# Moving 20 of 64 basis mixes from the preparation of a graph-network kernel into its first three passes

### Which function is being tuned?

```python
x = layernorm(x + gcn(x, edge_index, edge_weight, W1, b1, W2, b2))       # 10000 nodes, 5000 edges
x = layernorm(x + rgcn(x, edge_index, edge_type, basis1, att1, ..., basis2, att2, ...))
x = layernorm(x + attention(x, edge_index, W_qkv, b_qkv, W_ff, b_ff))
x = layernorm(x + sage(x, edge_index, W_l, W_r, b))

def rgcn_gate_layer(x, row, col, edge_type, basis, att, gate_w, root, bias):
    w = jnp.einsum('rb,bio->rio', att, basis)          # basis: 30 x 512 x 512 fp32, att: 2 x 30
    x_j = x[col]
    msgs = [sigmoid(x_j @ gate_w[r, :, 0])[:, None] * x_j @ w[r] for r in range(2)]
    msg = jnp.where((edge_type == 0)[:, None], msgs[0], msgs[1])
    return segment_sum(msg, row, num_segments=x.shape[0]) + x @ root + bias
# the rgcn runs this twice (basis1, then basis2)
```

### What was edited?

Preparation mixes chunks 0 to 43: twelve ahead of the lookup loop, ten in it (one every fourth step), one in each of the next 14 tiles, then one in four. Chunks 44 to 63 are mixed in the second block, one every eighth step over the 158 or so steps of E1, N2 and E2. Each is loaded in four transfers into space of the `rows` tile, multiplied in spare banks of PSUM and kept in space of the score rows. SyncE, TensorE and ScalarE take these steps in unrolled passes instead of loops. N3's gate loads and the loads of the second mixed set now stand at N3 and wait until the last chunk is mixed and stored. The stores and the broadcast of the sorted ids in preparation also come two and four tiles later.

```diff
--- before.py
+++ after.py
@@ -15,7 +15,11 @@
 NO_ROW = 1 << 20
-MIX_D, MIX_PLACE = 5, 10
+MIX_D, MIX_S, MIX_PLACE, MIX_ORDER = 5, 10, 12, 14
+QUARTERS, CHUNK = 4, 2048
+CHUNKS = DM // QUARTERS * DM // CHUNK
+MIXES, PREP_MIXES = 2 * CHUNKS, 44
+LATER_EVERY = 8
 WIDE = S_TILES * 128 + 4
...
@@ -166,8 +167,9 @@
             if c < ET // 2:
-                return MIX_PLACE + c + 1
-            return min(2 * CHUNKS, MIX_PLACE + ET // 2 + (2 * (c + 1 - ET // 2) + 2) // 3)
+                return MIX_PLACE + c // 2 + 1
+            beside = min(c + 1 - ET // 2, MIX_ORDER)
+            return min(PREP_MIXES, MIX_PLACE + ET // 4 + beside + (c + 1 - ET // 2 - beside) // 4)
@@ -406,7 +408,7 @@
-            tiles(3)
+            tiles(7)
             dve.wait_ge(flags_loaded, 32)
...
@@ -472,7 +474,7 @@
             for slot in range(2):
-                act.wait_ge(mix_stored[slot], 64 * (2 * CHUNKS // 4))
+                act.wait_ge(mix_stored[slot], 64 * (PREP_MIXES // 4))
@@ -499,13 +501,16 @@
-            def spread_ids():
+            def store_ids():
                 pool.wait_ge(dve_steps, mark["transposed"])
                 for d in "DS":
                     pool.dma_start(seg_dram[d][1:].rearrange("(h l) -> h l", l=128), idsT[d][0:tag[d].tiles, :])\
                         .then_inc(stored, 16)
                     pool.dma_start(seg_dram[d][0:1].rearrange("(a n) -> a n", a=1), minus7[:, :]).then_inc(stored, 16)
+
+            def spread_ids():
+
                 pool.wait_ge(stored, 4 * 16)
@@ -521,7 +526,9 @@
                 store_h(c - 4)
-                if c == tiles_at["transposed"] + 2:
+                if c == tiles_at["transposed"] + 4:
+                    store_ids()
+                if c == tiles_at["transposed"] + 6:
                     spread_ids()
@@ -595,7 +602,7 @@
             count("S")
-            for k in range(MIX_D, MIX_PLACE):
+            for k in range(MIX_D, MIX_S):
                 mix(k)
@@ -603,6 +610,7 @@
+            mix(MIX_S)
             pe.wait_ge(dve_steps, mark["node tables"])
@@ -625,14 +633,15 @@
+            mix(MIX_S + 1)
             pe.wait_ge(dve_steps, mark["node columns"])
             for t in range(ET):
                 look_up(t)
                 count_on(t)
                 if t % 2 == 0:
                     tile(t // 2)
-                else:
-                    mix(MIX_PLACE + t // 2)
+                elif t % 4 == 1:
+                    mix(MIX_PLACE + t // 4)
@@ -672,7 +681,7 @@
             view = [basis[layer].rearrange("b (s i) o -> (b s) (i o)", s=QUARTERS) for layer in range(2)]
-            for k in range(2 * CHUNKS):
+            for k in range(PREP_MIXES):
                 if k >= 2:
@@ -835,7 +844,10 @@
         prod = sb("prod", [128, DM])
-        srow = sb("srow", [HEADS, D_TILES * 128])
+        score_room = sb("score_room", [128, D_TILES * 128])
+        srow = score_room[0:HEADS, :]
+        mixed = score_room[:, 0:4 * 512].rearrange("p (s c n) -> p s c n", s=2, c=2)
+        bases = rows[0:BASES * QUARTERS, 2:4, :, :]
         scores = sb("scores", [128, 2, HEADS])
...
@@ -971,11 +986,61 @@
+        LATER = MIXES - PREP_MIXES
+        STEPS_BEFORE = {"E1": 0, "N2": D_TILES, "E2": D_TILES + NODE_STEPS}
+
+
+        def later_due(p, step):
+
+            at = STEPS_BEFORE[p] + step.c
+            return at // LATER_EVERY if at % LATER_EVERY == 0 and at // LATER_EVERY < LATER else None
+
+        def load_bases(sp, m):
+
+            if m >= 2:
+                sp.wait_ge(later_mixed, m - 1)
+            q = (PREP_MIXES + m) % CHUNKS
+            rows_of = par.basis[1].rearrange("b (s i) o -> (b s) (i o)", s=QUARTERS)
+            for j in range(4):
+                at = q * CHUNK + j * 512
+                sp.dma_start(bases[:, m % 2, j, :], rows_of[:, at:at + 512]).then_inc(bases_in[m % 2], 16)
+
+        def mix(pe, m):
+
+            pe.wait_ge(bases_in[m % 2], 64 * (m // 2 + 1))
+            if m >= 2:
+                pe.wait_ge(later_copied, m - 1)
+            for j in range(4):
+                last = nc.tensor.matmul(pM[32 * j:32 * j + 32, 2 + m % 2, :], P.factors[:, 1, :], bases[:, m % 2, j, :],
+                                        start=True, stop=True)
+            last.then_inc(later_mixed, 1)
+
+        def keep_mix(act, m):
+
+            slot, c = m // 2 % 2, m % 2
+            if c == 0 and m >= 4:
+                act.wait_ge(later_stored[slot], 64 * (m // 4))
+            act.wait_ge(later_mixed, m + 1)
+            nc.scalar.activation(mixed[:, slot, c, :], pM[:, 2 + m % 2, :], ACT.Copy).then_inc(later_copied, 1)
+            if c == 1:
+                act.wait_ge(later_copied, m + 1)
+                q = (PREP_MIXES + m) % CHUNKS // 2
+                view = X.mixed[1].rearrange("m (q c j n) -> m q c j n", c=2, j=4, n=512)
+                for j in range(4):
+                    to = view[:, q:q + 1, :, j, :].rearrange("m a c n -> m (a c) n")
+                    act.dma_start(to, mixed[32 * j:32 * j + RELATIONS * QUARTERS, slot, :, :]).then_inc(later_stored[slot], 16)
+
         def load_weights(sp, p):
             at = NAMES.index(p)
             upto = min(len(WEIGHTS), 2 + sum(NAMES.index(w[0]) <= at for w in WEIGHTS))
             done = 0 if not at else min(len(WEIGHTS), 2 + sum(NAMES.index(w[0]) < at for w in WEIGHTS))
+            if p in ("N2", "E2"):
+                upto = min(upto, 4)
+            if p == "N3":
+                done = 4
+                for slot in range(2):
+                    sp.wait_ge(later_stored[slot], 64 * len(range(2 * slot + 1, LATER, 4)))
             for n in range(done, upto):
@@ -1028,8 +1093,10 @@
                 edge = p[0] == "E"
-                if p in ("E1", "E3"):
-                    reader = "E3" if p == "E1" else "E4"
+                if p == "N3":
+                    sp.wait_ge(later_mixed, LATER)
+                if p in ("N3", "E3"):
+                    reader = "E3" if p == "N3" else "E4"
                     if p == "E3":
@@ -1088,12 +1155,20 @@
                         pipelined(sp, n, (0, load), (RESIDUAL[p], load_residual), (STORE_LAG[p], store))
+                elif p in ("E1", "E2"):
+                    def load_due(step, p=p):
+                        if later_due(p, step) is not None:
+                            load_bases(sp, later_due(p, step))
+                    unrolled(n, (0, load_due), (0, store))
                 elif p == "N2":
+                    def load_due(step, p=p):
+                        if later_due(p, step) is not None:
+                            load_bases(sp, later_due(p, step))
                     sp.wait_ge(consts_loaded, 6 * 16)
                     for table in (X.a1, X.x1):
                         for m in range(2):
                             sp.dma_start(table[N + 128 * m:N + 128 * (m + 1), :], b2[:, :]).then_inc(spare_filled, 16)
-                    pipelined(sp, n, (0, load), (STORE_LAG[p], store))
+                    unrolled(n, (0, load), (0, load_due), (STORE_LAG[p], store))
                 elif p in SCATTERED:
@@ -1338,8 +1413,16 @@
-                if p in ("E1", "E2"):
-                    pipelined(pe, n, (0, turn), (1, turn_back))
+                def mix_due(step, p=p):
+                    if later_due(p, step) is not None:
+                        mix(pe, later_due(p, step))
+
+                if p == "E1":
+                    unrolled(n, (0, turn), (1, turn_back), (7, mix_due))
+                    for c in range(NODE_STEPS):
+                        mix_due(Step(c), "N2")
+                elif p == "E2":
+                    unrolled(n, (0, turn), (1, turn_back), (7, mix_due))
                 elif p == "E5":
@@ -1348,6 +1431,7 @@
                     pe.wait_ge(consts_loaded, 6 * 16)
+                    pe.wait_ge(later_copied, LATER)
                     for m in range(2):
@@ -1485,10 +1569,14 @@
                     wait(act, AGG_USED[qa].through(qa))
+                def keep_due(step, p=p):
+                    if later_due(p, step) is not None:
+                        keep_mix(act, later_due(p, step))
+
                 if p in ("E1", "E2"):
-                    pipelined(act, n, (0, scale_edge), (2, copy_out))
+                    unrolled(n, (0, scale_edge), (2, copy_out), (8, keep_due))
                 elif p == "N2":
-                    pipelined(act, n, (0, prefill))
+                    unrolled(n, (0, prefill), (8, keep_due))
                 elif p == "N3":
...
```

More of the change, by code:

```diff
@@ L139, in prepare @@
         ps_xT, ps_h = bank("ps_xT"), bank("ps_h")
-        QUARTERS = 4
         K = BASES * QUARTERS
-        CHUNK = 2048
-        CHUNKS = DM // QUARTERS * DM // CHUNK
         bases = sb("bases", [K, 2, CHUNK])
         mixed = sb("mixed", [128, 2, 2, 512])
-        factors = sb("factors", [K, 2, 32])
+        factors = P.factors
         factors_zeroed, factors_loaded = sem("factors_zeroed"), sem("factors_loaded")
@@ L461, in _ @@
                 keep_mix(k)
```

(6 more changed lines are left out.)

### What does the profiler show before the change?

How to read it: one execution, slowest core, us unless ns; L and a number is a source line. 1 busy time by engine, 2 the same in 40 slices (tenths; PEclk the granted TensorE clock), 3 DMA queues, 4 the chain that set the end, 5 groups by cost and what they waited for, 6 DMA issues and landing times. The chain is left out here.

```text
span 3021.4 us, 48701 instructions
## 1 busy us (share of the span) xinstructions
PE 2257.6 (75%) x11650; PEld 1785.9 (59%) x11650; DVE 1954.7 (65%) x4345; ACT 1258.9 (42%) x2360; POOL 1212.9 (40%) x1496
## 2 busy tenths in 40 slices
PE   5676576502799998979889979999709900399998
PEld 2355455301488886857668868888607700387886
DVE  7457231566577776868756644444598977666887
ACT  0222233523477776645545541111102255434776
POOL 3011222566555553767611122222000077534776
PEclk9797889555699998999989989999859955699999
DMA  7896786676566665877867762222004388655887
GB/s 218 203 246 168 233 240 179 205 230 200 162 204 203 201 200 183 149 142 146 147 219 245 246 213 84 84 89 88 28 0 147 132 259 255 196 167 190 276 269 230
DMA packets 278609, 549.52 MB, mean 182 GB/s; under 512 B 44092, under 2 KB 86720, under 8 KB 270200
## 3 DMA queue, kind: packets, MB, share of 16 engines
q1 hardware_dynamic: 210712, 398.05, 42.8%
q0 software_dynamic: 63152, 144.78, 19.9%
q10 hardware_dynamic: 4656, 5.64, 0.7%
HBM read 395.21 MB, written 193.50 MB: 195 GB/s over the span
## 5 line engine op out<-in xcount | busy, mean ns | idle before, releaser
L1227 PE MATMUL pM<-w_hi,xT_hi 128*128 128x512 f32 (+1 forms) x1766 | 737.8, 418 | 2.6 <-DVE xT_lo L1543 1.8
L1230 PE MATMUL pM<-w_hi,xT_lo 128*128 128x512 f32 (+1 forms) x1766 | 698.4, 395 | 0.0
L1229 PE MATMUL pM<-w_lo,xT_hi 128*128 128x512 f32 (+1 forms) x1766 | 694.5, 393 | 0.0
L1122 POOL DMA_INDIRECT rows<-rows_r,last_D x316 | 344.6, 1090 | 513.8 <-DMA rows_r<-rows 297.4
L1230 PEld LDWEIGHTS pM<-w_hi,xT_lo 128*128 128x128 f32 x1766 | 335.4, 190 | 77.4
L1227 PEld LDWEIGHTS pM<-w_hi,xT_hi 128*128 128x128 f32 x1766 | 336.9, 191 | 60.6 <-DVE xT_lo L1543 4.3
L1229 PEld LDWEIGHTS pM<-w_lo,xT_hi 128*128 128x128 f32 x1766 | 337.9, 191 | 57.5
L1215 PE MATMUL pT<-ident,rows 128*128 128x128 f32 x1112 | 164.9, 278 | 247.2 <-DMA rows<-rows_x,gather_D 199.2
L1190 POOL TENSOR_TENSOR rstd<-ve,half 128x1 f32<-128x1 f32 x316 | 204.9, 649 | 251.1 <-DVE ve L1635 247.0
L1215 PEld LDWEIGHTS pT<-ident,rows 128*128 128x128 f32 x1112 | 137.4, 143 | 280.7 <-issue 248.6
L1215 PE MATMUL pT<-ident,y 128*128 128x128 f32 x656 | 134.1, 325 | 212.0 <-ACT y L1424 207.7
(11 more groups left out here) (292 smaller groups left out, 4593.2 us busy)
## 6 DMA issues: line engine op xcount, KB each, us to landing
rows<-rows_x SPq DMA_DIRECT2D x316, 256.0 KB, 3.2
bases<-in_L_gnn_basis_dram SPq DMA_DIRECT2D x64, 960.0 KB, 9.4
rows_x<-rows SPq DMA_DIRECT2D x237, 256.0 KB
rows_r<-rows SPq DMA_DIRECT2D x80, 256.0 KB
low_bc<-in_x_dram POOLq DMA_DIRECT2D x79, 256.0 KB, 7.7
rows<-in_x_dram SPq DMA_DIRECT2D x79, 256.0 KB, 2.8
rows_a<-rows SPq DMA_DIRECT2D x79, 256.0 KB, 2.7
rows<-rows_a SPq DMA_DIRECT2D x79, 256.0 KB
```

The costliest lines, as they stand in the source:

```text
L1122: pool.indirect_dma_start(out=tile[:, ring.slot(p, step), 0:width], out_offset=None, in_=source, in_offset=bass.IndirectOffsetOnAxis(ap=ta ...
L1227: nc.tensor.matmul(dst[:, 0:width], hi[:, at], high_w(k), start=begin and k == 0, stop=False, skip_group_check=not begin)
L1229: nc.tensor.matmul(dst[:, 0:width], hi[:, at], low_w(k), start=False, stop=False, skip_group_check=not begin)
L1230: last = nc.tensor.matmul(dst[:, 0:width], lo[:, at], high_w(k), start=False, stop=k == k_tiles - 1, skip_group_check=not begin)
```

### How fast was the old version?

| | before |
|---|---|
| runs | 3007.45, 3021.99, 3022.36 us |
| median | 3021.99 us |
| profiled execution, its own time | 3023.25 us |
| its span | 3021.4 us |
| TensorE busy (matmul) | 2257.6 us, 75% |
| VectorE / ScalarE / GpSimd busy | 1954.7 / 1258.9 / 1212.9 us |
| moved by DMA | 549.52 MB, 182 GB/s on average |
| mean granted TensorE clock | 0.86 of full |

### Faster or slower?

The edit hardly moved the run time (+0.40%).

The changed kernel takes 3031.64 us (median of 8, 3026.78 to 3036.58) against 3018.50 us (3007.45 to 3022.36): the ratio is 1.0040, 95% interval 1.0026 to 1.0053, so it is slower by 0.4%. The profiled execution took 3026.78 us, its span is 3025.0 us.

A forecast was written before the change was run, and what follows sets the result against it. The prediction took the preparation to be bound by transfers where the change acts: 3022 us less 53 there, plus 27 in E1, N2, E2 and N3, gives 2996 us, 8 times in 10 between 2968 and 3025.

The forecast's parts named there:

- The preparation bound by its transfers, 53 us shorter: Preparation, lookup loop and last stretch: DMA engines 89% busy set the pace, so fewer mixes save 23 and 30 us.
- 30 less 7: Lookup loop: half the mixes save 30 us, some 7 come back for two more chunks landing ahead: 23 us.
- about ten mixes fewer at 2.9 us: Last stretch of the preparation: a mix costs 2.9 us, so about ten fewer save 30 us.
- The 20 chunks run beside E1, N2 and E2 for 24 us, and 3 at N3: Moved chunks, about 20 MB, bring these passes near saturation and put back 27 us in all.
- The terms of 7, 10 and 7 us: Time put back by the moved chunks: 7 us each for E1 and E2, 10 for N2, whose row loads share a queue.
- the sum beside them: E1, N2 and E2, 263 us: chunks at 242 GB/s add 83 us of full DMA share to 181, near saturation.
- A mix at the lower clock costs about 2.1 us: E1, N2, E2: at granted 0.51 a mix's four matmuls take about 2.1 us, twice 1.06, within 1.6 us edge steps.
- N3's first loads wait for the last store, 3 us: Start of N3: its first loads now wait for the last mixed store, which puts back 3 us.
- The way to the other side: Strongest rival: N2's gathers and loads slow with every byte, passes give back some 75 us, about 3045 us; no separate chance.
- Slower by over 0.5%: Whole kernel: the outcome of being slower by more than 0.5%, given a chance of 0.13.

### Why was the prediction wrong?

The forecast was 2996 us and a change that makes the kernel faster; it takes 3031.64 us and is slower by 0.4%. The main cause is measured: the loads of the 20 moved chunks cost the first three passes (E1, N2, E2) 56 of the 63 us that leaving the chunks out of the preparation gains, and the other work on them more than takes the rest. With nothing of the 20 chunks done later the kernel took 2959.68 us against 3022.45 (ratio 0.9798). With their loads alone put back it took 3015.36 us. With their matmuls, copies and stores, but only two chunks loaded, it took 2983.88 us. So 56 us go to transfers and up to 24 to the in-order work.

- **The preparation bound by its transfers, 53 us shorter.** Right in kind, too small in size: 62 us. The lookup loop gave 22.2 us (110.6 to 88.4) where 30 less 7 were put down. That its 23 us came out is luck: a pair of steps took 4.4 us and not 4.0, so the 30 were 22, and the two chunks more ahead of the loop delayed nothing, since it began at 102.7 us in both traces. Behind it some 40 us came off, where 30 were expected for about ten mixes fewer at 2.9 us. The change takes out twelve there (34 to 22), which makes 35; in the last stretch the DMA share is down to 0.51, TensorE is 86% busy and most node tiles take 2.3 us.
- **The 20 chunks run beside E1, N2 and E2 for 24 us, and 3 at N3.** This is the step that failed. The passes lost 71 us: E1 15.6 instead of 7, N2 26.0 instead of 10, E2 17.3 instead of 7, the step into N3 8.8 instead of 3, and 3.1 between E1 and N2. The terms of 7, 10 and 7 us weren't worked out from anything, and the sum beside them spoke against them: 181 us of full DMA share were there and 83 came on top, 264 in a stretch of 263 us. Only passes that keep the DMA engines busy all the time could take that. These didn't: the stretch became 333 us long at a share of 0.76.

  A mean share doesn't say, either, what a chunk of 960 KB does to gathers and row loads of 128 KB in rings of four tiles. In N2, with the loads alone, a chunk holds the stores and the gathers back, VectorE waits up to 4.3 us, and what it misses isn't caught up: eight steps take 13.5 us instead of 11.0. Over the pass its waits for gathers, stores and row loads grew from 34 to 60 us, and the pass by 24.6. That the burst is part of it was shown by issuing the same four transfers of a chunk two steps apart: by the ratios to before, the loads' cost fell from 55 us to 27, by 28 us give or take 12. With a chunk in one transfer with rows of 8 KB it rose to 86 us. The whole change with its transfers two steps apart (and the mixes four steps later) took 3013.57 us against 3025.69, so it is 0.4% faster than before and no longer 0.4% slower.

  What the remaining 27 us are is not shown. N2 then ran at a DMA share of 0.91 and 267 GB/s, which fits a cost of the bytes themselves; that the chunks share a queue with the row loads and stores would be another reason, and loads from another queue, or of fewer bytes, weren't tried.
- **A mix at the lower clock costs about 2.1 us.** Its matmuls took 1.94 us at a granted clock of 0.50 (1.2 GHz), so the price was right. But it isn't only that: behind it in ScalarE's order stand a copy of 0.60 us and, every second time, 1.35 us of issuing stores, and E1's gathers wait for ScalarE. With the mixes and two chunks' loads put back, E1 was 12.4 us longer (both loads are in it), E2 5.2 and N2, where TensorE has nothing else, 2.7.
- **N3's first loads wait for the last store, 3 us.** It was 8.8. SyncE waited 3.6 us for the last mixed store, issued N3's weight loads at 796.50 us, and the first row tile behind them was used at 806.27. With neither a mix nor a wait ahead, 3.9 us remained: the two weight loads of 1 MB now stand at this joint.
- **The way to the other side** was named (these passes give back 75 us, the same transfers having only changed place, 3045 us) and is what happened, with 71 us; the time is 3032 and not 3045 because the preparation gave 62 us instead of 53. Slower by over 0.5% got a chance of 0.13, with no row named that spoke against it.

Why rows of 8 KB hold gathers up longer, at the same bytes, is not shown by a trace of single packets. The Trainium skill, page "DMA: Bandwidth & Descriptors", section "Queues, rings and completion order", says that each DMA engine goes round between the queues it has work for, a packet at a time. By that rule a gather's rows of 1 KB in one queue take turns with whatever the other queue holds, and larger ones there leave them a smaller share. The runs fit this: gathers and chunk loads are in different queues in the traces, and in N2 the longest wait for a gather was 1.9 us with nothing put back, 1.9 to 2.2 us with rows of 2 KB and 5.4 us with rows of 8 KB. The rule doesn't say why the stores were held up with four transfers of 2 KB rows together (19.3 us of waits) and not with one of 8 KB rows (none); this stays open.

The spans of the two profiled executions differ by 3.6 us, the medians by 13. The profiled execution of the changed kernel was the quickest of its eight, 5 us under its median, and that of the kernel before (3023.25 us) was 5 us above its own. Where the other 10 us lie is open, as no other execution has a profile. The costs of loads and of mixes, 56 and 24 us, add up to 80 us where the two together cost about 73 (1.0040 less 0.9798). Most of the difference is counted twice: the kernel with mixes still loaded two of the 20 chunks, some 5.6 us by the estimate of 2.8 us a chunk.

### What carries over to other kernels?

Work taken out of a stage bound by transfers is only gained if it goes where the transfers fit, and a mean DMA share of 0.69 is no proof of that: here the transfers of a 960 KB chunk cost 2.8 us beside a pass, and all its work 3.6, against 3.1 us saved in the preparation. First add the moved share to the share that is there: 181 and 83 us in 263 left nothing. Then look at how deep the rings of the receiving pass are and how long a moved transfer holds up theirs; cut it into pieces and issue them steps apart, and weigh the row size too. When an engine in the pass's chain gets the moved work, count all that stands in its order (matmuls, copy and issue of stores), not the matmuls alone.

### What was not expected of the hardware?

Fewer and larger transfers were the slower way here. Beside a pass of small gathers, 20 transfers of 960 KB with rows of 8 KB cost 86 us, 80 transfers of 240 KB with rows of 2 KB cost 55 us when issued four together, and 27 us when issued apart, for the same 19.7 MB. The DMA engines moved 225, 250 and 267 GB/s in N2 in these three cases.
